# Subtraction of the mean and scaling of each norm moved from VectorE to GpSimd

### What is the reference?

```python
def _ln(x, g, b):
    mu = jnp.mean(x, axis=-1, keepdims=True)
    var = jnp.mean(jnp.square(x - mu), axis=-1, keepdims=True)
    return (x - mu) * jax.lax.rsqrt(var + EPS) * g + b
...
for i in range(DEPTH):                      # DEPTH = 4
    h = _ln(x, ln1_g[i], ln1_b[i])          # self-attention, 16 heads of 64, 256 keys
    ...
    x = sa + x
    h = _ln(x, ln2_g[i], ln2_b[i])          # cross-attention, 16 heads of 64, 77 keys
    ...
    x = ca + x
    h = _ln(x, ln3_g[i], ln3_b[i])          # feed-forward, 256 -> 1024 -> 256
    ff = jax.nn.gelu(h @ w_ff1[i] + b_ff1[i], approximate=False) @ w_ff2[i] + b_ff2[i]
    x = ff + x
```

### Which lines change?

`ln_apply` on VectorE did subtraction and multiplication in one instruction for each half (128x256). Its replacement on GpSimd uses two tensor operations over both halves (128x512), the second in place behind a semaphore of its own, and stands right behind `ln_rstd` in GpSimd's list in each of the three stages. The very first norm of the kernel stays on VectorE.

```diff
+        def ln_apply_pool(pool, b, n):
+            pool.wait_ge(ln_rs, n + 1)
+            pool.wait_ge(ln_hT, n + GIVEN)
+            pool.tensor_tensor(norm[:, :, :], xs(b), mv[:, :, 0:1].to_broadcast([P, 2, C]), ALU.subtract).then_inc(ln_ce, 1)
+            pool.wait_ge(ln_ce, n)
+            pool.tensor_tensor(norm[:, :, :], norm[:, :, :], rstd[:, :].unsqueeze(2).to_broadcast([P, 2, C]), ALU.mult)\
+                .then_inc(ln_nm, 1)
...
# a_slot_dve (self-attention)
-            if new and h == 7:
-                ln_apply(dve, following(b, mode), a.lns + 1)
# a_slot_pool
             if new and h == 6:
                 ln_rstd(pool, a.lns + 1)
+                ln_apply_pool(pool, following(b, mode), a.lns + 1)
# b_slot_dve (cross-attention)
-                if p == 3:
-                    ln_apply(dve, following(b, mode), a.lns + 1)
# b_slot_pool
             if new and p == 2:
                 ln_rstd(pool, a.lns + 1)
+                ln_apply_pool(pool, following(b, mode), a.lns + 1)
# c_slot_dve (feed-forward)
-                if m == 3:
-                    ln_apply(dve, following(b, mode), a.lns + 1)
# c_slot_pool
             if m == 2:
                 ln_rstd(pool, a.lns + 1)
+                ln_apply_pool(pool, following(b, mode), a.lns + 1)
             pool.wait_ge(c_gh, N(0))
             pool.tensor_tensor(g_lo[m % 4], g_raw[m % 4], f(g_hi[m % 4]), ALU.subtract).then_inc(c_gw, 1)
```

More of the change, by code:

```diff
@@ L138, in build @@
         ln_hh = sem("ln_hh")
+        ln_ce = sem("ln_ce")
         ln_hT = sem("ln_hT")
```

### What does the profiler show before the change?

One profiled execution on the slowest core, in us unless ns is written; L12 is line 12 of the kernel. 1 busy time (PEld: TensorE's weight loads), 2 busy tenths in 40 slices (PEclk: granted clock), 3 DMA queues, 4 the chain that ended last, 5 costly groups with the idle time before them and its releaser, 6 DMA issues.

```text
span 3709.8 us, 89401 instructions
## 1 busy us (share of the span) xinstructions
PE 3511.1 (95%) x26618; PEld 3263.6 (88%) x26618; DVE 2951.8 (80%) x7250; ACT 2389.9 (64%) x8054; POOL 2159.8 (58%) x2686
## 2 busy tenths in 40 slices
PE   8999989999999989989999999999999998998888
PEld 7888989988889889988888989998898898998877
DVE  7888879966788879975788878995688887996677
ACT  6666668844666658863666667883566666885455
POOL 6656556665565656665666555665556655666311
PEclk9999989999999989999999998999999998999999
DMA  2000000000000000000000000000100000000100
GB/s 92 6 11 11 6 18 12 16 6 23 18 6 11 12 13 12 17 12 6 30 12 6 11 12 12 17 18 0 35 7 11 6 12 13 17 17 12 63 9 15
DMA packets 20730, 59.81 MB, mean 16 GB/s; under 512 B 3120, under 2 KB 7216, under 8 KB 20528
## 3 DMA queue, kind: packets, MB, share of 16 engines
q1 hardware_dynamic: 18656, 55.75, 4.5%
q10 hardware_dynamic: 1872, 1.62, 0.1%
HBM read 55.26 MB, written 2.10 MB: 15 GB/s over the span
## 4 chain that ended last, share of the span: by engine, by line
PE 67%; DVE 14%; issue 10%; ACT 5%; POOL 3%; DMA 0%; DVEq 0%; POOLq 0%; ACTq 0%; SPq 0%
PE sc L230 8%; PE pj L230 6%; PE pt L441 5%; PE pj L232 5%; PE pj L231 5%; PE sc L231 5%; PE sc L232 5%; PE pv L465 5%; PE po L230 3%; PE po L232 3%; PE po L231 3%; PE pv L466 3%; DVE hTl L327 2%; PE pv L231 2%; PE pv L230 2%
## 5 line engine op out<-in xcount | busy, mean ns | idle before, releaser
L621 POOL TENSOR_TENSOR prob<-prob,rsum 128x512 f32<-128x512 f32 x512 | 532.7, 1040 | 691.3 <-DVE rsum L543 691.0
L519 ACT ACTIVATE prob<-sc,nbias 128x256 f32<-128x256 f32 x1024 | 476.1, 470 | 189.6 <-DVE nbias L560 183.3
L508 ACT ACTIVATE part<-pv 64x256 f32<-64x256 f32 x512 | 193.5, 378 | 392.8 <-PE pv L466 390.8
L557 DVE TENSOR_REDUCE nmax<-sc 128x2 f32<-128x512 f32 x512 | 352.4, 688 | 60.0 <-PE sc L232 57.2
L612 POOL TENSOR_TENSOR otl<-otr,oth 128x256 fp32r<-128x256 f32 x512 | 376.4, 735 | 40.2
L865 POOL TENSOR_TENSOR prob<-prob,rsum 128x308 f32<-128x308 f32 x256 | 179.0, 699 | 360.8 <-DVE rsum L813 360.8
L564 DVE TENSOR_TENSOR ptl<-pt,pth 128x512 fp32r<-128x512 f32 x512 | 348.8, 681 | 12.0 <-ACT pth L501 11.9
L230 PE MATMUL sc<-qkh 64*128 64x256 f32 x1024 | 341.7, 334 | 14.7 <-issue 14.6
L609 POOL TENSOR_TENSOR oth<-otr,ones 128x256 fp32r<-128x256 f32 x512 | 315.7, 617 | 36.0 <-DVE otr L573 21.3
L465 PE MATMUL pv<-pth,vhl 128*128 128x256 f32 x1024 | 320.5, 335 | 16.6 <-DVE otr L573 16.0
L796 ACT ACTIVATE prob<-sc,nbias 128x77 f32<-128x77 f32 x1024 | 318.4, 324 | 25.3 <-DVE nbias L827 19.2
(11 more groups left out here) (237 smaller groups left out, 13751.7 us busy)
## 6 DMA issues: line engine op xcount, KB each, us to landing
staged<-in_wts SPq DMA_DIRECT2D x83, 512.0 KB, 3.3
landed<-in_wts SPq DMA_DIRECT2D x11, 512.0 KB, 6.4
out_y<-otr SPq DMA_DIRECT2D x8, 256.0 KB, 2.1
xres<-in_x SPq DMA_DIRECT2D x1, 1792.0 KB, 13.0
brow<-in_rows ACTq DMA_DIRECT2D x4, 384.0 KB, 3.7
prob<-in_wts SPq DMA_DIRECT2D x2, 512.0 KB, 3.6
prob<-in_ctx_t SPq DMA_DIRECT2D x1, 312.0 KB, 5.6
brow<-in_ctx_t SPq DMA_DIRECT2D x1, 312.0 KB, 6.6
```

Source lines behind the costliest of these rows:

```text
L519: last = act.activation(prob[:, m, q * S:(q + 1) * S], sc[m][:, q * S:(q + 1) * S], ACT.Exp, bias=nbias[:, m, q:q + 1], scale=SCALE, accum ...
L557: dve.tensor_reduce(nmax[:, m, 0:2], sc[m][:, :].rearrange("p (q k) -> p q k", q=2), AX.X, ALU.max, negate=True).then_inc(a_mx, 1)
L621: pool.tensor_tensor(v, v, rsum[:, (h - 1) % 2, 0:2].unsqueeze(2).to_broadcast([P, 2, S]), ALU.mult).then_inc(a_nm, 1)
```

### What were the times without the change?

| | |
|---|---|
| time, median of 3 runs | 3706.52 us (3704.55 to 3707.48) |
| profiled execution: time, span | 3711.65 us, 3709.8 us |
| TensorE matmul, busy | 3511.1 us (95%) |
| VectorE (DVE), busy | 2951.8 us (80%) |
| ScalarE (ACT), busy | 2389.9 us (64%) |
| GpSimd (POOL), busy | 2159.8 us (58%) |
| granted TensorE clock, mean | 0.973 |
| chain that ended last: TensorE, VectorE, issue, ScalarE, GpSimd | 67%, 14%, 10%, 5%, 3% |

### What was expected?

The prediction took TensorE, busy 95% of the span, to bound the kernel. Late starts of 0 to +15 us, less a few us from a shorter VectorE, gave 3709 us, with a range of 3697 to 3727 us.

### Faster or slower?

The edit hardly moved the run time (+0.45%).

The kernel after the change took 3723.82 us (median of 6 runs, 3717.59 to 3729.18), the kernel before 3706.11 us (median of 6, 3704.55 to 3709.12): a ratio of 1.0045, 95% interval 1.0032 to 1.0057. It is slower by 17.7 us.

The account below looks back on a forecast made before the run.

Parts of the forecast that it names:

- TensorE bounds it: Whole kernel: TensorE is busy 95% of the span and runs almost without a gap in the attention slots.
- VectorE's relief is worth little: VectorE's two subtractions, about 0.41 us per norm, lie mostly in its slack; taking 96 times 0.8 us away buys little.
- The rival that the prediction named: Cross-attention: VectorE's relief shortens TensorE's 0.38 us wait, nothing late; 32 times 0.3, about 3696 us; faster by over 0.2%: 0.18.
- Self-attention: Self-attention slots: the next GpSimd multiplication moves back about 1.2 us, still just before its transposes; no change.
- Cross-attention: Cross-attention: late multiplication makes transposes 0.5 to 0.9 us late; 0.1 to 0.6 us per element remain, 3 to 19 over 32.
- Feed-forward: Feed-forward: norm ready about 2611.2, just before transposes at 2611.31; some tenths late at the slower price, 0 to 10 us.
- The sum: Whole kernel: 0 to +15 us from late starts, less a few us from a shorter VectorE.
- a discount: Whole kernel: a few us taken off the late starts for a shorter VectorE, freed of 0.8 us in the next slot.
- the hidden wait: Cross-attention: TensorE's 0.38 us wait for VectorE, right behind the transposes, hides about that much of their lateness.

### Why was the prediction right in its range, and low in its middle?

**The outcome.** The kernel became slower by 17.7 us (3706.11 to 3723.82 us, ratio 1.0045), inside the forecast of 3697 to 3727 us, 3 us from its upper end, and 15 us above its likeliest value of 3709 us; "within 0.2%" had been given the largest chance (0.45), and "slower by over 0.2%" (0.37) came. The main cause is that GpSimd works its list in order: two operations of about 1.05 us, put behind the deviation, make the next thing that TensorE needs late. In cross-attention that is the multiplication by the reciprocal sums, for which TensorE's transposes wait 0.57 us; the element goes from 33.51 to 33.81 us. In the feed-forward it is the norm itself, and the element goes from 13.04 to 13.47 us. Over 32 elements each this makes 9.6 and 13.8 us at most (9.4 and 10.9 us in the 28 intervals between neighbours within a stage; in that pair of traces self-attention came out 4.0 us shorter). With the change in cross-attention alone the kernel took 3717.85 us, in the feed-forward alone 3720.19 us, in self-attention alone 3701.55 us, each beside 3706.56 us for the kernel before: +11.3, +13.6 and -5.0 us.

**TensorE bounds it, and VectorE's relief is worth little: right.** With the subtraction and the scaling left out on both engines the kernel took 3706.87 us, a ratio of 1.0003 (0.9994 to 1.0013). The rival that the prediction named, a gain of about 10 us by a shorter VectorE, has no support as it stood: the waits of TensorE for VectorE that the relief should have shortened hang on where VectorE's small operations meet GpSimd's. In that kernel such a meeting made the element of cross-attention 0.19 us longer, so a relief worth some us elsewhere is not ruled out.

**Self-attention: right, with a reservation.** The next multiplication was to come just before its transposes. It ends 0.11 us before them (1850.59 and 1850.70 us in the trace after), and the element stays at 56.84 us. One more operation of GpSimd there made 57.40 us of it. And it holds only since VectorE is relieved: with the same work on GpSimd and VectorE's kept, the element took 57.23 us.

**Cross-attention: right in mechanism and size.** The transposes of a slot were to be 0.5 to 0.9 us late, since the multiplication ahead of them stands behind the new work, of which TensorE's next wait of 0.38 us for VectorE would hide about that much, leaving 0.1 to 0.6 us. The interval between the transposes grew by 0.72 us (3.60 to 4.32), 0.35 us came back in the next interval and 0.09 us two intervals on, and about 0.3 us stayed.

**Feed-forward: the term that was too small.** The prediction had the norm ready at 2611.2 us in the trace before, ahead of transposes at 2611.31, and allowed 0 to 10 us. It counted the two operations end to end. GpSimd waits 0.20 us between the deviation and the subtraction and 0.08 us between the two operations, for its own results, and the subtraction took 1.14 us there. So the norm was late in each element, by 0.43 us in the element's time: 10.9 us over the 28 intervals within the stage, 13.8 us over 32. With the statistics and the deviation one slot earlier, and the two operations where the change has them, the norm was ready 0.3 us ahead of its transposes and the element was back at 13.04 us.

**The sum: added up too low, and a discount counted twice.** The two stages as the prediction priced them, 3 to 19 us in cross-attention and 0 to 10 us in the feed-forward, add up to 3 to 29 us, with a middle of 16; it wrote 0 to 15 us. It then took a few us off for a VectorE with less to do. What came back in cross-attention, 0.35 and 0.09 us, was for the most part the hidden wait that had been taken off already, and it is not VectorE's relief: with the same work put on GpSimd and VectorE's own kept, the same two intervals were as short (4.22 us each, from 4.57 and 4.35). So the middle came out near +3 us instead of +18, and the measured 17.7 us lie above the sum as it was written. That the range holds them is owed to its upper end, which was set some 5 us above that sum.

**What the prediction did not have: collisions.** VectorE's operation on the maxima of the scores takes 0.17 us by itself, and in the kernel before every one of the 331 (of 672 in the two attentions) that took over 0.3 us ended within 0.06 us of the end of an operation of GpSimd. The Trainium skill, SBUF — State Buffer, section "SBUF: two separate sides", says that GpSimd shares a pair of ports with VectorE's operations in two-port modes or with two inputs in SBUF, under an exclusive lock, and that the one that comes second waits for the other's whole instruction. The traces agree for VectorE's operations from SBUF to SBUF on the maxima (0.17 to 0.58 us), the subtractions (2.25 us for two in place of some 0.8) and the low part of the norm, with two inputs (0.69 to 1.58 us); the reduction to the maxima, which reads PSUM, kept to 0.67 to 0.69 us in self-attention. Which mode VectorE's operations ran in, no run shows. The traces disagree in one place: beside GpSimd's operation for the deviation (128x2, 0.70 us) 28 operations on the maxima ran from start to end in 0.17 us, without a wait. Collisions did not make the main cost of the change, which the late results explain, but they decide what a repair is worth. With the same work moved in cross-attention behind GpSimd's next pair split (the high and low part of a head pair's output) and one slot ahead in the feed-forward, nothing of the multiplications was late and the kernel still took 3742.48 us: in cross-attention an operation on the maxima was held until the pair split ended, and in the feed-forward the low part of the activations of slot 1 stood behind the norm. With the two operations spread over two slots of cross-attention, and the deviation one slot earlier in the feed-forward, it took 3699.59 us, a ratio of 0.9983 (0.9974 to 0.9993) to the kernel before, with 33.08 us per element in cross-attention: the transposes were in time, and fewer operations of VectorE were held up (96 of 224, before 136).

**What stays open.** With self-attention alone on GpSimd the kernel was 5 us faster (0.9986, 0.9977 to 0.9995). Its elements are shorter by 0.03 us, 1 us in all. Part of the rest goes with the granted clock of TensorE, whose median over the executions was 0.976, beside 0.9745 for the kernel before: the latter took 3700.75 to 3705.11 us in the three executions at 0.977 and 3710.15 to 3715.26 us in the three at 0.970 to 0.972. At 0.976 four executions with self-attention alone took 3699.98 to 3702.90 us, and two of the kernel before 3702.80 and 3704.67 us, so some 2 us are left without a cause. A version with the spread work in cross-attention alone was not run.

### What carries over to other kernels?

An engine with 42% idle time, as GpSimd had here, is no free place for work: it works in order, so look for the result that stands next in its list, how long its reader can wait, and put the work where that reader has slack, in pieces if need be. Add to the price of a chain of operations on one engine the waits between them, here 0.08 to 0.20 us each. And where two engines hold each other up, time a repair by stage and by slot, for moved work takes its collisions along.

### What did the runs show of the hardware?

A small operation can cost what its neighbour does: VectorE's 128x4 operation took 0.17 us or up to 0.71 us in the kernels before and after, by what GpSimd was doing; beside GpSimd's operation for the deviation (128x2, 0.70 us) the 128x2 operation of the same kind took 0.17 us all 28 times. It goes the other way too: GpSimd's subtraction took 1.04 us as a rule and 1.14 us where VectorE had begun a cast 0.05 us earlier (2591.56 and 2591.61 in the trace after), and with the weight split moved its low part of the weights took 1.53 us in place of 1.28 where VectorE was still at the low part of the norm.

Single elements are longer than their neighbours. In the kernel with cross-attention alone on GpSimd two neighbours in self-attention, the same work to the instruction, took 58.38 and 56.85 us; the stretches they lie in (start and end, length, busy time and count of TensorE, its weight loads, VectorE, ScalarE and GpSimd, then TensorE's granted clock, DMA share and GB/s):

```profile
1036.00:1093.00 57.00, 55.99 (x412) 50.92 (x411) 46.86 (x105) 37.62 (x112) 32.86 (x39) 0.97 0.03 9
1093.00:1150.00 57.00, 55.99 (x423) 50.90 (x421) 47.89 (x107) 37.84 (x113) 34.42 (x40) 1.00 0.03 9
```

TensorE was busy for 56 of 57 us in both (the longer element reaches past its stretch, so its counts are smaller). The second had the full granted clock of 1.00 (2.4 GHz), the first 0.97 on average: from 1058.3 to 1061.4 us it was 0.50, the lower level of 1.2 GHz. Ahead of that TensorE had waited 1.01 us for the low part of the norm (until 1057.72 us); its neighbour had the same wait of 1.01 us and kept 1.00, so what decides it is not shown. Such elements, about 1.5 us longer, fall within self-attention of several kernels, the one before included, at changing places; the first interval of a self-attention stage is longer by up to some 4 us in some layers of every kernel. So whole times of one kernel differ by some us, and the median time per element is the better measure.
